# The expert mixture run inside the second half of the two-way recurrence, instead of after it

**Profiler page.** The page is one execution under the profiler, slowest core; times in us unless marked ns, Lnnn a source line. Parts: engine busy times, 40 slices in busy tenths (PEclk is TensorE's granted clock), DMA queues, the critical chain, the costliest instruction groups (busy, mean ns, idle before and its releaser), DMA issues. The chain is left out here.

```text
span 9963.9 us, 297470 instructions
## 1 busy us (share of the span) xinstructions
PE 8765.8 (88%) x110718; PEld 5300.3 (53%) x110718; DVE 6422.0 (64%) x30815; ACT 5376.0 (54%) x14913; POOL 1698.3 (17%) x1094
## 2 busy tenths in 40 slices
PE   7888888888885499999999999999999997888888
PEld 4555554555552166666666666666666663344433
DVE  6777776777775666666666666666666664444444
ACT  6777776777775344444444444444444443444444
POOL 4555554555551000000000000000000000000000
PEclk9999998999997655555555555555555557999999
DMA  0000000000002300000000000000000001111110
GB/s 21 13 12 13 12 13 15 20 20 20 20 20 68 97 12 11 11 11 12 11 11 11 12 11 11 11 12 11 11 11 11 11 11 33 33 32 33 32 32 24
DMA packets 308240, 195.73 MB, mean 20 GB/s; under 512 B 189904, under 2 KB 298880, under 8 KB 307600
## 3 DMA queue, kind: packets, MB, share of 16 engines
q1 hardware_dynamic: 307856, 189.74, 6.7%
HBM read 99.05 MB, written 90.57 MB: 19 GB/s over the span
## 5 line engine op out<-in xcount | busy, mean ns | idle before, releaser
L955 ACT ACTIVATE g_rz<-g_RZ 128x32 f32<-128x32 f32 x3168 | 631.9, 199 | 2609.6 <-PE g_RZ L873 2591.2
L873 PEld LDWEIGHTS g_RZ<-g_zh,g_wh 128*128 128x128 f16 x19002 | 987.3, 107 | 1466.6 <-DVE g_zh L1014 1334.1
L873 PE MATMUL g_RZ<-g_zh,g_wh 128*128 128x16 f16 x19002 | 1472.4, 180 | 289.0 <-DVE g_zh L1014 9.6
L1009 DVE TENSOR_TENSOR_SCAN g_pre_n<-g_rz,g_NX 128x32 f32<-128x32 f32 x3168 | 701.3, 221 | 1463.5 <-ACT g_rz L955 1463.5
L873 PE MATMUL g_RZ<-g_zn,g_wh 128*128 128x16 f16 x19002 | 1557.9, 180 | 2.3 <-DVE g_zn L1022 2.3
L873 PE MATMUL g_NX<-g_zn,g_wh 128*128 128x16 f16 x9501 | 1273.2, 188 | 0.0
L1155 POOL TENSOR_TENSOR m_base<-m_h,m_xn 128x384 f32<-128x384 f32 x66 | 65.6, 995 | 6791.4 <-DVE m_xn L1318 6790.5
L873 PE MATMUL g_NX<-g_zh,g_wh 128*128 128x16 f16 x9501 | 1179.1, 188 | 0.0
L873 PEld LDWEIGHTS g_RZ<-g_zn,g_wh 128*128 128x128 f16 x19002 | 994.1, 108 | 183.4 <-DVE g_zn L1022 2.4
L957 ACT ACTIVATE g_omz<-g_rz,g_one_s 128x16 f32<-128x16 f32 x3168 | 974.8, 308 | 103.1
L483 POOL TENSOR_TENSOR s<-s,mx 128x784 f32<-128x784 f32 x512 | 866.5, 1692 | 950.0 <-DVE mx L567 921.4
(11 more groups left out here) (223 smaller groups left out, 16739.5 us busy)
## 6 DMA issues: line engine op xcount, KB each, us to landing
hist<-g_h SPq DMA_DIRECT2D x198, 128.0 KB, 1.8
g_x<-x_hi SPq DMA_DIRECT2D x396, 32.0 KB, 1.7
g_x<-x_lo SPq DMA_DIRECT2D x396, 32.0 KB, 1.8
m_fr<-hist SPq DMA_DIRECT2D x66, 192.0 KB, 3.1
m_rev<-hist SPq DMA_DIRECT2D x66, 192.0 KB, 3.2
m_res<-resid SPq DMA_DIRECT2D x66, 192.0 KB, 3.0
out<-m_y SPq DMA_DIRECT2D x66, 192.0 KB, 1.9
tok<-xo SPq DMA_DIRECT2D x64, 196.0 KB, 2.0
```

The source lines that it names most:

```text
L873: return nc.tensor.matmul(dst, a, b, start=start, stop=True, skip_group_check=True)
L955: nc.scalar.activation(rz[:, :, :, 1], RZ[u][:, :, j, :], ACT.Sigmoid, scale=unscale).then_inc(rz_ready, 1)
L1009: V.tensor_tensor_scan(pre_n[:].rearrange("p b e -> p (b e)"), rz[:, 0].rearrange("p b e -> p (b e)"), NX[u][:, j].rearrange("p b e -> p ( ...
```

**Starting point.**

| what | before |
|---|---|
| median of three runs | 9964.6 us |
| the profiled execution's own time | 9968.33 us |
| its span in the trace | 9963.9 us |
| mean granted TensorE clock over the span | 0.726 |
| busy: TensorE / VectorE / ScalarE / GpSimd | 88% / 64% / 54% / 17% |
| first state products of the recurrence, from the timeline | 3486.13 us |
| last state products of the recurrence | 8303.17 us |

**Computes.**

```python
def step(h, xt):                       # once per position, forward and in reverse
    gh = h @ w_hh.T + b_hh
    r = sigmoid(xt[:, :H] + gh[:, :H])
    z = sigmoid(xt[:, H:2*H] + gh[:, H:2*H])
    n = tanh(xt[:, 2*H:] + r * gh[:, 2*H:])
    return (1.0 - z) * n + z * h
...
g = sigmoid(concatenate([fwd_out, rev_out], -1) @ gate_w.T + gate_b)
out = (g * fwd_out + (1.0 - g) * rev_out) @ out_w.T + out_b + residual
...
logits = tokens @ router_w.T           # tokens: layer norm of the sum so far
rw, re = top_k(softmax(logits), 2); rw = rw / rw.sum(-1, keepdims=True)
combine = zeros.at[arange(N)[:, None], re].set(rw)
for e in range(8):
    out = out + combine[:, e:e+1] * (gelu(tokens @ w1[e] + b1[e]) @ w2[e] + b2[e])
```

**Patch.**

`gru` and `mixture` become one program, `recur`. The mixture of the two outermost positions that are known starts when the recurrence is half through: at iteration i (16 steps) of 198, tile i - 100 takes the forward states of block i - 1 and the reverse states of the same positions from `hist`, and the mirrored block. There are 99 tiles of 256 columns instead of 66 of 384. Each piece of a tile's work has a fixed step (`AT_...`), modulo 16, and up to four tiles are under way at once; four iterations without a recurrence end the kernel. In each step TensorE's pieces stand between the products with the `z*h` part and those with the `(1-z)*n` part; on ScalarE and VectorE they stand behind the step's own work.

Other edits in the same diff: sigmoid becomes tanh of half the argument (so that one table set holds tanh and gelu), with the halves folded into weights and biases; the candidate gate's state product goes first and has 32 columns instead of 16, and one semaphore, after all nine products, replaces two; blocks have 8 steps instead of 16; the reciprocal square root and the rank sums go to GpSimd; the experts are taken in pairs, with 64 rows in (up) or 64 columns out (down), instead of with half-empty 128x128 weights.

```diff
-T16 = 16
-NBLK = S // T16
+T8 = 8
+NBLK = S // T8
+NP = NE // 2
+IT = 2 * T8
+NIT = S // IT
+TILES = NIT // 2
+FIRST = TILES + 1
+AT_GATE, AT_GATED, AT_MIX, AT_SUM, AT_CENTER, AT_SQUARE, AT_MEAN = 3, 6, 7, 8, 8, 10, 11
+AT_VAR, AT_GUESS, AT_RSTD, AT_BASE, AT_ROUTE, AT_KEEP, AT_RANK, AT_CHOOSE = 13, 14, 14, 21, 22, 24, 26, 28
+AT_SHARE, AT_COMB, AT_TURN, AT_CT, AT_SPLIT, AT_B2 = 30, 30, 31, 32, 32, 37
+AT_UP = (33, 37, 41, 45)
+SPREAD, GELU, WEIGH, DOWN = 1, 2, (2, 4), 5
+AT_OUT = 52
...
+        def due(i, at, j):
+            if at % IT != j:
+                return None
+            n = i - FIRST - at // IT
+            return n if not isinstance(n, int) or 0 <= n < TILES else None
...
-                for g, dst in enumerate((RZ[u][:, 0, j], RZ[u][:, 1, j], NX[u][:, j, :, 0])):
-                    m = mm(dst, wh1[:, g, :], part[:])
-                    if not low:
-                        m = mm(dst, wh2[:, g, :], part[:])
-                    if last and g == 1:
-                        m.then_inc(gates_ready, 1)
+                twice = part[:].unsqueeze(2).broadcast_to([128, B, 2])
+                for g, dst, src in ((2, NX[u][:, j], twice), (0, RZ[u][:, 0, j], part[:]), (1, RZ[u][:, 1, j], part[:])):
+                    for w in (w1, w2):
+                        if w is not None:
+                            m = mm(dst, w[:, g, :], src)
                 if last:
-                    m.then_inc(nh_ready, 1)
+                    m.then_inc(gates_ready, 1)
...
+            def recurrence(i, jj, between):
...
+                if more or j < T - 1:
+                    to = (u, j + 1) if j < T - 1 else (1 - u, 0)
+                    pe.wait_ge(zh1_ready, s + 1)
+                    state(zh1, wz1, wz2, *to)
+                    pe.wait_ge(zh2_ready, s + 1)
+                    state(zh2, wz1, None, *to)
+                between()
+                if more or j < T - 1:
+                    pe.wait_ge(zn1_ready, s + 1)
+                    state(zn1, wh1, wh2, *to)
+                    pe.wait_ge(zn2_ready, s + 1)
+                    state(zn2, wh1, None, *to, last=True)
...
+            def mixture(i, odd, j):
...
+                    mm(A_[:, 0:TW], gf[:], wide(fw[:]), stop=False)
...
+                n = due(i, AT_CENTER, j)
+                if n is not None:
+                    pe.wait_ge(on["summed"], n + 1)
...
+                    mm(B_[:, 0:TW], center[:], h2[:]).then_inc(on["centered"], 1)
...
+                        for a in (0, 1):
+                            last = mm(U[a][:, 0:TW], w_up[half[a], p].rearrange("p e c -> p (e c)"),
+                                      xn[(odd + FIRST + AT_UP[p] // IT) % 2][half[a], :])
+                        last.then_inc(on["up_done"], 1)
...
+                        for a in (0, 1):
+                            last = mm(W[:, TW * a:TW * a + TW], sel16[:, p, a, :], cs[:])
...
+                        for a in (0, 1):
+                            last = mm(Y[half[a], 0:TW], w_dn[:, p, :], hm[a][:], start=False, stop=p == NP - 1)
...
+            def body(i, odd, live):
+                for j in range(IT):
+                    def between():
+                        if j == 0 and isinstance(i, int) and i == FIRST:
+                            pe.wait_ge(ready, 3)
+                        if live:
+                            mixture(i, odd, j)
+                    if steps(i):
+                        recurrence(i, j, between)
+                    else:
+                        between()
...
-                        nc.scalar.activation(rz[:, :, :, 1], RZ[u][:, :, j, :], ACT.Sigmoid, scale=unscale).then_inc(rz_ready, 1)
+                A(rz[:, :, :, 1], RZ[u][:, :, j, :], ACT.Tanh, scale=0.5 * unscale).then_inc(rz_ready, 1)
...
+                        for a in (0, 1):
+                            A(hg[a][:], U[a][:, 0:TW], ACT.Gelu, bias=b1[:, p:p + 1]).then_inc(on["gelu_done"], 1)
...
-                        V.tensor_tensor(zh1[:], rz[:, 1, :, 1], before, ALU.mult).then_inc(zh1_ready, 1)
-                        V.tensor_tensor(zh[:], rz[:, 1, :, 1], before, ALU.mult).then_inc(zh_ready, 1)
+                V.scalar_tensor_tensor(halves(zh1[:]), z, 1.0, before, ALU.add, ALU.mult).then_inc(zh1_ready, 1)
+                V.scalar_tensor_tensor(halves(zh[:]), z, 1.0, before, ALU.add, ALU.mult).then_inc(zh_ready, 1)
...
+                            V.tensor_tensor(hm[a][:], hg[a][:], W[:, TW * a:TW * a + TW], ALU.mult).then_inc(on["weighted"], 1)
...
+                n = due(i, AT_RSTD, j)
+                if n is not None:
+                    pool.wait_ge(on["guessed"], n + 1)
+                    pool.wait_ge(on["var_scaled"], n + 1)
+                    for k in (0, 1):
...
+                    P.tensor_tensor(xn[(odd + FIRST + AT_RSTD // IT) % 2][:], cen[:], rs[:], ALU.mult).then_inc(on["normed"], 1)
```

More of the change, by code:

```diff
@@ L12 @@
 F16 = mybir.dt.float16
+I32 = mybir.dt.int32
 ACT = mybir.ActivationFunctionType
@@ new lines, in recur @@
+        w_up, w_dn = mb("w_up", [128, NP, 2, C]), mb("w_dn", [128, NP, C])
+        bw, sel = mb("bw", [2 * NE, 128]), mb("sel", [2 * NE, NE, 128])
+        sel16 = mb("sel16", [48, NP, 2, 128], F16)
+        mv, low, rank_at = mb("mv", [128, 10]), mb("low", [128, NE, NE]), mb("rank_at", [128, NE])
+        eps, newton = mb("eps", [128, 1]), mb("newton", [128, 4])
+        vs = [mb(f"vs{k}", [128, 2 * IT * HB]) for k in (0, 1)]
+        b1 = mb("b1", [128, NP])
+        fw, rv, res = mb("fw", [128, 2, IT, HB]), mb("rv", [128, 2, IT, HB]), mb("res", [128, 2, IT * HB])
@@ new lines, in recur @@
+        gate, dif, both, mix, h2, sq, cen, var, rs, nw = (mb(k, [128, 2 * IT * HB]) for k in ("gate", "dif", "both", "mix", "h2", "sq", "cen", "var", "rs", "nw"))
+        xn, base = ([mb(f"{k}{u}", [128, 2 * IT * HB]) for u in (0, 1)] for k in ("xn", "base"))
+        NG = 4
+        lg, lc, two_l, less, share, part, rank, chosen, comb = (
+            mb(k, [128, NG, NE]) for k in ("lg", "lc", "two_l", "less", "share", "part", "rank", "chosen", "comb"))
+        beat, lead = mb("beat", [128, NG, NE, NE]), mb("lead", [128, NG, NE, NE])
@@ new lines, in recur @@
+        lsum = mb("lsum", [128, NG])
+        TW = 2 * IT * HB
+        ct, cs = mb("ct", [2 * NE, TW]), mb("cs", [48, TW], F16)
+        hg, hm = ([mb(f"{k}{a}", [128, TW]) for a in (0, 1)] for k in ("hg", "hm"))
+        y = mb("y", [128, 2, IT * HB])
+        G = [bank("g_G0"), bank("g_G1")]
+        RZ = [g[:, 0:2 * T * B].rearrange("p (g t b) -> p g t b", g=2, t=T) for g in G]
+        NX = [g[:, 2 * T * B:].rearrange("p (t b e) -> p t b e", t=T, e=2) for g in G]
+        A_, B_, W, Y = (bank("m_" + k) for k in "ABWY")
@@ new lines, in recur, with iterations, pairs @@
+        on = {k: sem("m_" + k) for k in names}
+        block = ctx.enter_context(nc.Block())
+        flat = lambda t: t.rearrange("p a b -> p (a b)")
+        def due(i, at, j):
[3 more added lines that the diff above has]
+            return n if not isinstance(n, int) or 0 <= n < TILES else None
+        def iterations(eng, body):
+            def pairs(first, last):
+                with nc.Fori(0, (last - first) // 2, engines=[eng.engine], hint_back_edge=True) as k:
+                    for u in (0, 1):
+                        body(2 * k + (first + u), (first + u) % 2, first > FIRST)
+            body(0, 0, False)
+            pairs(1, FIRST - 1)
+            for i in range(FIRST - 1, FIRST + 4):
+                body(i, i % 2, True)
+            pairs(FIRST + 4, NIT - 2)
+            for i in range(NIT - 2, NIT + 4):
+                body(i, i % 2, True)
@@ L834, in _, with steps @@
+        def steps(i):
+            return range(IT) if not isinstance(i, int) or i < NIT else ()
         @block.sync
@@ L844, in load @@
                         .then_inc(x_loaded[u], 16)
[L846 to L850, removed]
+            load_x(0, 0)
+            load_x(1, 1)
+            wx = wexp.rearrange("p (e k c) -> p e k c", e=NE, k=2)
+            for dst, src in ((center[:], consts[1]), (mean[:], consts[2]), (ow[:], out_w), (rw[:], router), (bw[:], b2w),
+                             (flat(sel[:]), sel_c), (mv[:], mvec), (flat(low[:]), low_c), (rank_at[:], rank_c)):
+                sp.dma_start(dst, src).then_inc(shifted, 16)
@@ new lines, in _, with load_tile @@
+            parts = hist.rearrange("p (a c) -> p a c", a=2)
+            half = T * HB
+            def load_tile(i, fresh):
+                for b in (0, 1):
+                    if not fresh:
+                        k = NIT - 1 - i if b else i
+                        sp.dma_start(res[:, b], resid[:, bass.ds(k * (2 * half), 2 * half)]).then_inc(loaded, 16)
+                    for a in (0, 1):
+                        r = slice(C * a, C * a + C)
+                        for t, d in ((fw, 0), (rv, 1)):
+                            if (b == d) == fresh:
+                                k = i if fresh else NIT - 1 - i
```

(220 more changed lines are left out.)

576 lines of the change are left out of this document (226 added, 350 removed).

**After the run.** Run time went up by 5.0%.

The kernel became slower: 10,467.7 us (median of 4 runs, 10,465.47 to 10,469.5) against 9971.49 us (median of 4 runs of the kernel before, beside the first three the one made on the same occasion), a ratio of 1.0498 with a 95% interval of 1.048 to 1.0516. The profiled execution took 10,467.48 us, its span is 10,465.7 us, and the mean granted TensorE clock over the span fell from 0.726 to 0.648.

What follows compares the result with a forecast made beforehand. It took the recurrence as a latency-bound ring lengthened by nearly all inserted TensorE time: 9964.6 - 1660 + 60 + 64 + 1568 x 0.71 = 9542 us. It predicted 9560 us, range 9230 to 10,100.

Steps and rivals of the forecast that it cites:

- the recurrence's ring: The recurrence before the change: a loop bound by latency, 1.52 us a step, which nearly all inserted TensorE time lengthens.
- The clock: Steps carrying the mixture: larger products between small ones make the high clock likelier, not certain; before, recurrence 0.50, mixture 0.94.
- The rest of the sum: Steps carrying the mixture: 0.73 us of products a step, 0.71 us added in each of 1568 steps.
- the experts' 873 of 1317 us: The experts' products in the mixture: their 873 us of 1317 halve if the new pairs overlap.
- the 11.7 us a tile: The mixture's smaller tiles: estimated 11.7 us for a tile of 256 columns, 0.73 us a step.
- The other side: Steps carrying the mixture: at the low clock, inserted work nearly doubles to 1.3 us, kernel near 10,400 us; chance slower 0.17.
- No hole between a step's two groups of products with the old state: Between the `z*h` and `(1-z)*n` products: no gap (6000.83 to 6000.86 us), so inserted TensorE time lengthens the step.
- The other engines' work hidden behind TensorE: Steps carrying the mixture: ScalarE, VectorE and GpSimd work should hide behind the inserted TensorE time.
- late producers: Steps carrying the mixture: 0.06 us added for inputs made late, such as the norm's input from VectorE.
- The small terms: Additions to the sum: 0.04 us in 1600 earlier steps for an extra product, and 60 us at the end.
- The ninth product: Ahead of the sigmoid in 1600 earlier steps: one more product to wait for, costing 0.04 us a step.
- the tail: End of the kernel: the last tiles' work after the recurrence, 60 us.

**Why the prediction was wrong.**

The prediction said 9560 us, faster; the kernel took 10,467.7 us. The main cause: the mixture's TensorE work lies in the recurrence's ring at the low clock, granted 0.50, or 1.2 GHz. The steps that carry it went from 1.52 to 2.85 us, 1563 of them, +2079 us, and the stage of 1660 us that was taken away doesn't pay for that. Against the steps without it, TensorE's busy time grew by 1.12 us a step and its idle time by 0.19 us.

- *The clock: wrong, and the step that failed.* The sum priced the inserted products at the clock they had as a stage of their own, 0.94, on the ground that larger products between the small ones make the high clock likelier. The clock stayed at 0.50 for the whole second half, at 0.89 busy. With two more 512-column products in each step, which compute nothing, the clock went to 0.95, the mixture's products from 1.29 to 0.80 us a step (sums of groups that overlap a little), and the kernel to 9764.8 us, 703 us less with more to do. The Trainium skill, "TensorE: Matmul & The Clock Gate", section "What's actually happening", states that the throttled clock is the default and that activity releases it. By that rule, the traces agree as far as they go: added activity raised it from 0.50 to 0.95, but a TensorE 0.94 busy, in the recurrence before, kept the low clock.
- *The rest of the sum: about right at the other clock.* It gave 0.73 us of products and a step of 1.52 + 0.71 = 2.23 us. Measured at clock 0.95: 0.80 us of products. Seven steps at clock 1.00, in the run with one added product in each step, took 2.28 us each; the same pieces at 0.50, with none added, took 2.80 us. The experts' products did pair as assumed. Part of the agreement is luck: the experts' 873 of 1317 us sets a sum of overlapping groups, which come to 1519 us in all, against time counted once, and the 11.7 us a tile was an estimate without its working.
- *The other side: named, and it came.* The sentence on the strongest way to the other side said 1.3 us a step and a kernel near 10,400 us if the clock stayed low. Measured: 1.31 us more a step and 10,467.7 us. The mechanism was right; that the size fits so well is partly luck, since 0.19 of the 1.31 us is waiting. The chance of 0.17 was too low for the rows: the recurrence, 0.94 busy at clock 0.50, already showed that a busy TensorE is not given the high clock for being busy.
- *No hole between a step's two groups of products with the old state: right.* From the first group through the mixture's pieces to the last product TensorE waits only 48 us in 350 steps, 0.14 us a step. What the prediction left out is that a hole lies elsewhere, behind the step's last product, where ScalarE and VectorE have the ring in about four of five steps. With the pieces moved there the kernel took 9577.1 us. Part of that gain is the place, 0.4 to 0.55 us a step at the low clock by estimates from short stretches, and part the clock, which rose to 0.66 by itself.
- *The other engines' work hidden behind TensorE: not wholly.* TensorE's idle time grew by 0.19 us a step, nearly all of it waits for VectorE. The sum had 0.06 us for late producers; the wait for the norm's input alone was 16.0 us in 350 steps, 0.05 us a step. With the mixture's products cut to 16 columns the step was 2.01 us, not the 1.6 us of a ring without them, and 0.33 us of it was added idle time. VectorE's small products are held up while GpSimd works, 761 ns instead of 176 at worst; how much of the waiting that makes is not shown.
- *The small terms: right or harmless.* The ninth product and the other edits cost 0.025 us a step in the first half (0.04 forecast), the tail 58 us (60 forecast).

What was not shown: the price of dealing out by itself, against the mixture of before. With the new pieces all behind the recurrence the kernel took 10,402.4 us, since those pieces take 2015 us alone, at clock 0.62 and with GpSimd's root in the chain. Place and clock are not independent either: with both the pieces moved and two products added the kernel took 9688.7 us at clock 0.86. Steps with the same pieces price the place at 0.2 us a step at clock 1.00; why moving the pieces changes the clock is not shown.

**What to carry to other kernels.**

Matmul time moved from a stage at the high clock into a stage at the low one must be priced at the low clock, unless a row shows the blend at the high one. Before work is dealt out into a ring, look for the stretch in which the receiving engine is off the ring: here behind the step's last product, not between its products. And if the clock is what costs, products that compute nothing but raise it can pay for themselves: here two a step did, and one a step, at 10,206.4 us, did not bring the kernel under its time before.

**What the runs showed that was not expected.**

Products that compute nothing made the kernel faster: two of 512 columns a step, 10,467.7 to 9764.8 us, clock 0.50 to 0.95; one of them left the clock going to and fro between its levels (0.66 to 0.70 on average) and gave 10,206.4 us. Moving the same work to another place in the step raised the clock to 0.66 with nothing added. And a VectorE subtraction of 16 columns took up to 761 ns instead of 176 beside GpSimd's 256-column work.
